# The skip projection of the graph layer moves from the prepare stage into the edge stage, and VectorE's steps in the prepare stage are reordered

**Trace summary.** The page is one execution under the profiler, slowest core; times in us unless marked ns, Lnnn a source line. Parts: engine busy times, 40 slices in busy tenths (PEclk is TensorE's granted clock), DMA queues, the critical chain, the costliest instruction groups (busy, mean ns, idle before and its releaser), DMA issues. The chain is left out here.

```text
span 3387.6 us, 51805 instructions
## 1 busy us (share of the span) xinstructions
PE 2611.1 (77%) x12660; PEld 2039.9 (60%) x12661; DVE 2516.3 (74%) x5225; ACT 1278.1 (38%) x2901; POOL 1996.0 (59%) x2065
## 2 busy tenths in 40 slices
PE   6999588889898889888888888888810160499992
PEld 3444366777777667767677777676600160499991
DVE  5888588888888888888888888888836761244444
ACT  3555044444444444444444444444300120144440
POOL 1222677777777777777777777777715407433330
PEclk8999799999999999999999999999955555799996
DMA  7443789999999998998999989988824305322226
GB/s 202 134 136 132 244 270 279 277 283 292 276 280 288 282 277 275 278 282 278 294 279 280 279 283 281 279 276 281 279 71 140 102 12 174 117 71 71 72 71 237
DMA packets 389620, 737.97 MB, mean 218 GB/s; under 512 B 53413, under 2 KB 272209, under 8 KB 376148
## 3 DMA queue, kind: packets, MB, share of 16 engines
q1 hardware_dynamic: 247780, 352.63, 35.5%
q0 software_dynamic: 120496, 364.69, 32.7%
q10 hardware_dynamic: 21312, 20.29, 1.8%
HBM read 527.38 MB, written 211.09 MB: 218 GB/s over the span
## 5 line engine op out<-in xcount | busy, mean ns | idle before, releaser
L717 POOL DMA_INDIRECT arena<-q_d,arena x832 | 799.5, 961 | 253.6 <-issue 243.9
L715 POOL DMA_INDIRECT arena<-kv_d,arena x832 | 797.6, 959 | 254.7 <-issue 244.1
L794 PE MATMUL banks<-arena 128*128 128x256 f32 x3328 | 793.1, 391 | 48.6 <-DMA arena<-in_edge_cols 30.8
L794 PEld LDWEIGHTS banks<-arena 128*128 128x128 f32 x3328 | 650.2, 198 | 144.6 <-issue 22.3
L820 PE MATMUL banks<-arena 128*128 128x273 f32 x1664 | 511.8, 436 | 44.4 <-ACT arena L927 29.6
L927 ACT ACTIVATE arena<-banks 128x273 f32<-128x273 f32 x832 | 321.0, 397 | 263.4 <-PE banks L820 244.9
L820 PEld LDWEIGHTS banks<-arena 128*128 128x128 f32 x1664 | 297.4, 203 | 196.4 <-ACT arena L927 142.8
L1049 DVE TENSOR_TENSOR arena<-arena,banks 128x1024 f32<-128x1024 f32 x208 | 252.6, 1214 | 139.1 <-DMA arena<-q_d,arena 130.3
L1540 POOL DMA_INDIRECT y_d<-arena x105 | 127.2, 1211 | 279.1 <-DVE arena L1851 267.9
L351 PE MATMUL banks<-arena 128*128 128x512 f32 x588 | 267.6, 605 | 10.2 <-ACT arena L395 4.7
L1051 DVE TENSOR_TENSOR banks<-arena,banks 128x1024 f32<-128x1024 f32 x208 | 255.6, 1229 | 7.2
(11 more groups left out here) (276 smaller groups left out, 3984.9 us busy)
## 6 DMA issues: line engine op xcount, KB each, us to landing
part_d<-arena SPq DMA_DIRECT2D x104, 1092.0 KB, 8.7
arena<-in_edge_cols SPq DMA_DIRECT2D x104, 1024.0 KB
slot_d<-arena SPq DMA_DIRECT2D x105, 136.0 KB
arena<-slot_d SPq DMA_DIRECT2D x105, 136.0 KB
arena<-kv_d,arena POOLq DMA_INDIRECT x832
arena<-q_d,arena POOLq DMA_INDIRECT x832
kv_d<-arena SPq DMA_DIRECT2D x49, 256.0 KB
arena<-y_d SPq DMA_DIRECT2D x7, 1792.0 KB, 10.0
```

The lines of the kernel that those rows point to most:

```text
L715: eng.indirect_dma_start(kv[b][:, t], None, kv_d, bass.IndirectOffsetOnAxis(src_c[b][:, t:t + 1].bitcast(I32), 0)).then_inc(done, 16)
L717: eng.indirect_dma_start(q[b][:, t], None, q_d, bass.IndirectOffsetOnAxis(dst_c[b][:, t:t + 1].bitcast(I32), 0)).then_inc(done, 16)
L794: mm = eng.matmul(E_ps[h][:, t * D:(t + 1) * D], ea[b][:, c, e:e + P], we[:, c], start=c == 0, stop=c == KD - 1)
```

**Timings so far.**

- median of three runs: 3393.49 us (3390.02 to 3398.55)
- the profiled execution, its time: 3389.53 us
- its span: 3387.6 us
- TensorE busy: 2611.1 us, 77%
- VectorE busy: 2516.3 us, 74%
- GpSimd busy: 1996.0 us, 59%
- ScalarE busy: 1278.1 us, 38%
- 40 to 340 us (prepare): TensorE, VectorE, GpSimd busy: 286.18, 263.70, 80.96 us of 300
- the same stretch: granted clock, DMA share: 0.98, 0.41
- 1500 to 1544 us (edges): TensorE, VectorE, GpSimd busy: 38.81, 38.75, 33.55 us of 44
- the same stretch: granted clock, DMA share: 0.96, 0.89

**Reference program.**

```python
def _L0_gnn_ref(x, edge_index, edge_attr, Wq, bq, Wk, bk, Wv, bv, We, Ws, bs):
    ...
    q = (x @ Wq + bq).reshape(n, H, C)
    k = (x @ Wk + bk).reshape(n, H, C)
    v = (x @ Wv + bv).reshape(n, H, C)
    e = (edge_attr @ We).reshape(-1, H, C)
    kj = k[src] + e
    alpha = jnp.einsum('ehc,ehc->eh', q[dst], kj) / jnp.sqrt(jnp.float32(C))
    # softmax over the edges of one destination, then the sum of (v[src] + e) * alpha
    ...
    out = out.reshape(n, H * C) + (x @ Ws + bs)
    return out

xn = _layernorm(x, axis=-1)
x = x + _L0_gnn_ref(xn, ...) + _L0_mix_ref(xn[None], ...)[0]
x = x + _L0_ffn_ref(_layernorm(x, axis=-1)[None], ...)[0]
```

**Change tried.** The prepare stage no longer multiplies by `Ws`: its third product has 256 columns (queries alone), VectorE adds one bias to it, and what is stored is `xb`, the input plus bias, rather than the skip sum. The edge stage loads `Ws`, multiplies the transposed normed tile by it in slot 7 of the mix, adds the product to the loaded `xb` on VectorE in slot 8, and TensorE waits for that add before it overwrites the bank in slot 9. In the prepare stage VectorE norms tile i + 1 ahead of keys and values of tile i, and the mix values and the naming of the tile change places in its order.

```diff
@@ prepare, SyncE: the stores of a tile
+                eng.wait_ge(xb_ready, i + 1)
+                eng.dma_start(xb_d[bass.ds(i * P, P), :], xb[b]).then_inc(xb_out[b], 16)
                 eng.wait_ge(kv_sb, i + 1)
                 eng.dma_start(kv_d[bass.ds(i * P, P), :], kv[b]).then_inc(stored[b], 16)
-                eng.wait_ge(xs_sb, i + 1)
-                eng.dma_start(q_d[bass.ds(i * P, P), :], qs[b][:, 0:D]).then_inc(stored[b], 16)
-                eng.dma_start(xs_d[bass.ds(i * P, P), :], qs[b][:, D:]).then_inc(stored[b], 16)
+                eng.wait_ge(q_sb, i + 1)
+                eng.dma_start(q_d[bass.ds(i * P, P), :], q[b]).then_inc(stored[b], 16)
@@ prepare, TensorE
-                products(i, b, 2, MX, mix_ps, mk_sb, 2 * i)
-                products(i, b, 0, KV[b], kv_ps, kv_sb, i - 1)
-                products(i, b, 1, QS, qs_ps, xs_sb, i)
+                products(i, b, 3, 2, MX[:], mix_ps, mk_sb, 2 * i, 1)
+                products(i, b, 0, 2, KV[b][:], kv_ps, kv_sb, i - 1, 2)
+                products(i, b, 2, 1, Q[:, 0:D], q_ps, q_sb, i, 1)
@@ prepare, VectorE
             def queries(i, b):
-                eng.wait_ge(qs_ps, i + 1)
-                eng.wait_ge(xb_ready, i + 1)
-                eng.tensor_tensor(qs[b][:, 0:D], QS[:, 0:D], b6[:, 2], ALU.add)
-                eng.tensor_tensor(qs[b][:, D:], QS[:, D:], xb[b], ALU.add).then_inc(xs_sb, 1)
+                eng.wait_ge(q_ps, i + 1)
+                eng.tensor_tensor(q[b], Q[:, 0:D], b6[:, 2], ALU.add).then_inc(q_sb, 1)
@@ prepare, VectorE, the step of a tile
                 find_tile(i, b)
                 mix_keys(i, b)
-                mix_values(i, b)
                 negative(i, b)
-                keys_values(i, b, u)
                 if not isinstance(i, int) or i < NT - 1:
                     normalise(i + 1, 1 - b, u + b)
+                keys_values(i, b, u)
+                name_tile(i, b)
                 queries(i, b)
+                mix_values(i, b)
                 feature(i, b, u)
                 if not isinstance(i, int) or i >= 1:
                     count_edges(i - 1, 1 - b, u - 1 + b)
-                name_tile(i, b)
@@ edges_and_mix, TensorE, the slots of the mix
+                elif s == 7:
+                    eng.wait_ge(y_sb[0], k + 1)
+                    for c in range(KD):
+                        mm = eng.matmul(M[:, 0:D], xnT[:, c], ws[:, c], start=c == 0, stop=c == KD - 1)
+                    mm.then_inc(skip_ps, 1)
                 elif s == 9:
                     eng.wait_ge(z_sb[0], k + 1)
+                    eng.wait_ge(skip_sb, k + 1)
                     for c in range(KD):
                         mm = eng.transpose(M[:, c * P:(c + 1) * P], z[:, c * P:(c + 1) * P], ident[:])
                     mm.then_inc(zT_ps, 1)
@@ edges_and_mix, VectorE, the slots of the mix
                 elif s == 6 and seen(k):
                     eng.wait_ge(scaled2, k)
-                    eng.wait_ge(mx_xs_in, 16 * k)
-                    eng.tensor_tensor(mx_out, mx_out, mx_xs, ALU.add).then_inc(summed, 1)
+                    eng.wait_ge(skip_sb, k)
+                    eng.tensor_tensor(mx_out, mx_out, mx_xb, ALU.add).then_inc(summed, 1)
...
+                elif s == 8:
+                    eng.wait_ge(skip_ps, k + 1)
+                    eng.wait_ge(mx_xb_in, 16 * (k + 1))
+                    eng.tensor_tensor(mx_xb, M[:, 0:D], mx_xb, ALU.add).then_inc(skip_sb, 1)
```

More of the change, by code:

```diff
@@ L137, in build @@
         xn_d = dram("xn_d", [NP, D])
-        xs_d = dram("xs_d", [NP, D])
+        xb_d = dram("xb_d", [NP, D])
         x1_d = dram("x1_d", [NP, D])
@@ L162, in build @@
                 Carve(arena, ARENA), x, dst, (src_cols, dst_cols, prev_cols),
-                (L0_gnn_Wk, L0_gnn_Wv, L0_gnn_Wq, L0_gnn_Ws, L0_mix_Wk, L0_mix_Wv),
+                (L0_gnn_Wk, L0_gnn_Wv, L0_gnn_Wq, L0_mix_Wk, L0_mix_Wv),
                 (L0_gnn_bk, L0_gnn_bv, L0_gnn_bq, L0_gnn_bs, L0_mix_bk, L0_mix_bv, L0_mix_ln2_b),
-                kv_d, q_d, xn_d, xs_d, extra_d)
+                kv_d, q_d, xn_d, xb_d, extra_d)
         stage(edges_and_mix, ident, eps, src_t, dst_t, (rank_f, first_f, name_f), state, Carve(arena, ARENA), wide,
                       dst, edge_cols, L0_gnn_We,
-                      (L0_mix_Wq, L0_mix_Wo, L0_mix_W1, L0_mix_W2), (L0_mix_bq, L0_mix_b1),
+                      (L0_mix_Wq, L0_mix_Wo, L0_mix_W1, L0_mix_W2, L0_gnn_Ws), (L0_mix_bq, L0_mix_b1),
                       (L0_mix_bo, L0_mix_ln1_g, L0_mix_ln1_b, L0_mix_b2, L0_mix_ln2_g),
-                      kv_d, q_d, xn_d, xs_d, x1_d, part_d, slot_d)
+                      kv_d, q_d, xn_d, xb_d, x1_d, part_d, slot_d)
         stage(merge, ident, Carve(arena, ARENA), (next_cols, next2_cols), part_d, extra_d)
@@ L176, in prepare @@
 def prepare(nc, sem, psum, ident, eps, src_t, dst_t, tables, state, node_f, last_i, carve, x, dst, cols, weights, biases,
-            kv_d, q_d, xn_d, xs_d, extra_d):
-    w6 = carve(6, KD, D)
+            kv_d, q_d, xn_d, xb_d, extra_d):
+    w5 = carve(5, KD, D)
     b6 = carve(7, D)
@@ L186, in prepare @@
     kv = [carve(2 * D) for _ in range(2)]
-    qs = [carve(2 * D) for _ in range(2)]
+    q = [carve(D) for _ in range(2)]
     mk = [carve(D) for _ in range(2)]
@@ L215, in prepare @@
         "pa_stats", "pa_mom", "pa_std", "pa_rstd", "xn_ready"))
[L216 to L219, removed]
+    xnT_ps, xnT_sb, kv_ps, q_ps, mix_ps, acc_done = (sem(n) for n in (
+        "xnT_ps", "xnT_sb", "kv_ps", "q_ps", "mixkv_ps", "state_added"))
+    kv_sb, xb_ready, q_sb, mk_sb, neg_sb, exp_sb, phi_sb = (sem(n) for n in (
+        "kv_sb", "xb_ready", "q_sb", "mixk_sb", "neg_sb", "exp_sb", "phi_sb"))
     stored = [sem(f"pa_stored{b}") for b in range(2)]
+    xb_out = [sem(f"xb_out{b}") for b in range(2)]
     bias_made = sem("bias_made")
@@ L227, in prepare @@
     nodes_in = [sem(f"nodes_in{b}") for b in range(2)]
-    T, KV, QS, MX, A0, A1 = (psum[0], psum[6]), (psum[1], psum[7]), psum[2], psum[3], psum[4], psum[5]
+    T, KV, Q, MX, A0, A1 = (psum[0], psum[6]), (psum[1], psum[7]), psum[2], psum[3], psum[4], psum[5]
     HALF = TILES // 2
@@ L247, in _ @@
             eng.dma_start(xt[1], x[P:2 * P, :]).then_inc(x_in[1], 16)
-            for w in (4, 5, 0, 1, 2, 3):
-                eng.dma_start(w6[:, w], weights[w].rearrange("(k p) n -> p k n", p=P)).then_inc(loaded, 16)
+            for w in (3, 4, 0, 1, 2):
+                eng.dma_start(w5[:, w], weights[w].rearrange("(k p) n -> p k n", p=P)).then_inc(loaded, 16)
             for w in range(7):
@@ L275, in _ @@
             for b in range(2):
-                eng.wait_ge(stored[b], 64 * ((NT + 1 - b) // 2))
+                eng.wait_ge(stored[b], 48 * ((NT + 1 - b) // 2))
+                eng.wait_ge(xb_out[b], 16 * ((NT + 1 - b) // 2))
             eng.wait_ge(extra_out, 16)
@@ L312, in add_x @@
                 if not isinstance(i, int) or i >= 2:
-                    hold(eng, xs_sb, i - 1, passed)
+                    eng.wait_ge(xb_out[b], 16 * u)
                 eng.tensor_tensor(xb[b], xt[b], b6[:, 3], ALU.add).then_inc(xb_ready, 1)
@@ L344, in columns, with products @@
                 mm.then_inc(xnT_ps, 1)
-            def products(i, b, n, bank, done, out_of, count):
+            def products(i, b, first, wide, bank, done, out_of, count, ring):
                 eng.wait_ge(xnT_sb, i + 1)
-                if not isinstance(i, int) or i >= (2 if n == 0 else 1):
+                if not isinstance(i, int) or i >= ring:
                     eng.wait_ge(out_of, count)
                 for c in range(KD):
-                    mm = eng.matmul(bank[:].rearrange("p (w n) -> p w n", w=2), xnT[b][:, c],
-                                    w6[:, 2 * n:2 * n + 2, c], start=c == 0, stop=c == KD - 1)
+                    mm = eng.matmul(bank.rearrange("p (w n) -> p w n", w=wide), xnT[b][:, c],
+                                    w5[:, first:first + wide, c], start=c == 0, stop=c == KD - 1)
                 mm.then_inc(done, 1)
             def step(i, b, u, state=True):
-                products(i, b, 2, MX, mix_ps, mk_sb, 2 * i)
-                products(i, b, 0, KV[b], kv_ps, kv_sb, i - 1)
-                products(i, b, 1, QS, qs_ps, xs_sb, i)
+                products(i, b, 3, 2, MX[:], mix_ps, mk_sb, 2 * i, 1)
+                products(i, b, 0, 2, KV[b][:], kv_ps, kv_sb, i - 1, 2)
+                products(i, b, 2, 1, Q[:, 0:D], q_ps, q_sb, i, 1)
                 if not isinstance(i, int) or i < NT - 1:
@@ L371, in _ @@
             mm.then_inc(ends_ps, 1)
-            eng.wait_ge(loaded, 6 * 16)
+            eng.wait_ge(loaded, 5 * 16)
             eng.wait_ge(ends_sb, 1)
@@ L424, in normalise @@
                 if not isinstance(i, int) or i >= 2:
-                    eng.wait_ge(stored[b], 64 * u)
+                    eng.wait_ge(stored[b], 48 * u)
                 eng.tensor_scalar(xn[b], xt[b], mom[b][:, 0:1], rstd, ALU.subtract, ALU.mult).then_inc(xn_ready, 1)
```

(18 more changed lines are left out.)

**Estimate beforehand.** The prediction took VectorE to bound the prepare stage and the gathers to pace the edge stage. It summed 3393.5 - 34 + 7 = 3366 us, between 3350 and 3386.

**Effect.** Run time went down by 0.51%.

The kernel takes 3376.88 us (median of five runs, 3371.97 to 3378.32) against 3393.49 us (five runs of the kernel before, 3388.53 to 3398.55): ratio 0.9949, 95% interval 0.9935 to 0.9964, so it is faster by 16.6 us.

The account below looks back on a forecast made before the run.

Parts of the forecast that it names:

- the skip product leaving: Prepare stage: the change takes 0.90 us from TensorE, which could then run at 5.41 us a tile instead of 6.31.
- adds nothing more: Prepare stage: the earlier norm takes the transposes off the edge of TensorE's round, with no further gain.
- A tile at 5.6 us, 34 us in all: Prepare stage: 5.6 us a tile, bound by VectorE, a gain of 0.7 us on each of 49 tiles, 34 us.
- 5.57 and 0.1 us: Prepare stage: VectorE's round less one add, 5.57 us, plus about 0.1 us as the minimum follows at once on its add.
- The edge stage pays 7 us, through the add ahead of the naming of the gathers: Edge stage: the new VectorE add stands ahead of naming the next gathers, charged 0.15 us on each of 49 tiles, 7 us.
- VectorE's slack takes most of TensorE's delay: Edge stage: TensorE's transposes come some 2.7 us later; VectorE's 2.24 us of gather waits per two groups should absorb most.
- The way named for a slower kernel: Edge stage: late transposes of softmax weights exceed VectorE's slack, 1.3 us per pair of groups, 64 us, 3423 us; slower: 0.05.
- The sum: Whole kernel: 3393.5 us less 34 us in the prepare stage plus 7 us in the edge stage, 3366 us.

**Why the kernel got 16.6 us faster and not 27.**

The main cause: a tile of the prepare stage takes 5.81 us instead of 6.31, which brings the first gather of the edge stage forward by 25.4 us. It takes both parts of the change: the products of a tile fall from 5.41 to 4.56 us, and VectorE's new order takes the next tile's norm out of a wait for the current tile's keys and values. The edge stage takes 11.0 us of it back through a wait that the change puts on TensorE.

- **The shorter product pays, but not by itself.** The forecast gave the prepare stage's gain to the skip product leaving, and said of the earlier norm that it "adds nothing more". This step failed. With the projection moved and VectorE's old order the first gather came only 9.2 us earlier and the kernel took 3395.70 us, no gain. With the new order alone the first gather came 16.1 us later and the kernel took 3407.88 us. Together they give 25.4 us. The old order has a ring, a chain that leads from one tile to the next: the keys-and-values product, its add, the norm, the transposes and the next products. With the projection moved it is 6.13 us long, and the shorter last product does not touch it. The new order cuts that ring. It also puts the mix values behind the last product's adds, and TensorE waits for them: with the long product that ring is about 6.5 us (an estimate, 5.41 us of products and 1.13 us of adds), with the short one about 5.4 us (4.56 and 0.80 us). The exchanges that make up the new order were not run one by one, so it stays open whether the norm's move with the mix values left early would do better.
- **A tile at 5.6 us, 34 us in all.** The mechanism, bound by VectorE, was right, and the size off: 5.81 us and 25.4 us. The missing term is a collision with GpSimd: a VectorE instruction that runs beside one of GpSimd takes longer. The last step of the edge count takes 0.714 us beside GpSimd's lookup of a tile's nodes, where it took 0.345 us before. With GpSimd's lookup later, VectorE's minimum in the mix keys was hit instead, and a tile stayed at 5.83 us. With GpSimd's add cut to 8 columns as well a tile took 5.58 us. That this is the forecast's 5.6 is in part luck: its own terms, 5.57 and 0.1 us, come to 5.67 us and 31 us in all, and the 5.58 us is the mean of tiles of 5.41 and 5.73 us, the longer one with an idle time of 0.19 us at the turn of the loop that the forecast left out.
- **The edge stage pays 7 us, through the add ahead of the naming of the gathers.** Measured were 11.0 us, and the mechanism named was the wrong one, so that the size came near was luck. With the add of the same size at the same place, but TensorE not waiting for it, the stage took 2137.1 us against 2136.7 before the change and 2147.7 after it. So VectorE's time was free, and the loss is TensorE's wait before it may overwrite the shared bank (38.1 us in 28 waits). The product's own time was not the loss either, as that kernel makes it at full size. With the product cut to one column instead the stage took 2154.9 us, but at a lower granted clock, 0.93 against 0.96, so that run does not measure the product.
- **VectorE's slack takes most of TensorE's delay.** Right: its wait for gathers went from 130.3 to 41.6 us, while its wait for the softmax weights grew from 3.4 to 93.6 us, and the stage grew by 11.0 us only. The way named for a slower kernel, late transposes of the softmax weights, is real, but most of it was carried.
- **The sum.** 25.4 us gained, 11.0 us and 2.0 us lost is 12.4 us between the two profiled executions (spans of 3387.6 and 3375.2 us). The medians differ by 16.6 us; the profiled execution of the kernel before, 3389.53 us, lies 4.0 us under its median. The forecast time was 3366 us, the measured 3376.88 us: the prepare stage gave 8.6 us less than the 34 us, the edge stage took 4.0 us more than the 7 us, and 2.0 us are the spread of the rest.

**What to carry to other kernels.**

Before a cut on one engine is counted as a gain, follow the ring from one round to the next through the other engines in their program order: a cut outside the ring is worth only what the next ring leaves, and a reordering that looks worthless or harmful by itself can be what releases it. When work moves into a stage with slack, ask first which engine must now wait for it before it may reuse a buffer or a bank; the work itself may be free and that wait not. And when an instruction that releases GpSimd moves, look at what VectorE will be doing beside it.

**What the runs showed of the hardware.**

- **An instruction of GpSimd holds VectorE up, but only in some of its instructions.** VectorE's step with two inputs in SBUF took 0.71 us instead of 0.34 beside a GpSimd indirect DMA of 1.01 us, and a comparison of two SBUF inputs 0.85 us instead of 0.28; each ended 0.2 us behind GpSimd's instruction. A minimum of one SBUF input took up to 0.72 us instead of 0.29 beside a GpSimd add. An add of a PSUM and an SBUF input that ran beside the same GpSimd add kept its 0.42 us. The Trainium skill, "SBUF — State Buffer", section "SBUF: two separate sides", says that the two engines share a port pair as an "exclusive lock", taken by VectorE when an instruction has two SBUF inputs, against a GpSimd instruction that reads SBUF, or runs in a two-port mode, and that whichever starts first has it for its whole instruction. The trace agrees on which instructions are held up, with the numbers above, but not on the whole instruction: in the kernel after, between 60 and 300 us, the same comparison began 0.04 us behind the start of the indirect DMA (median of 41 tiles) and kept its 0.28 us.
- **TensorE's clock can take back what a shorter product saves.** With the skip product cut to one column, the granted clock of the whole execution was 0.875 to 0.883 in all ten runs, against 0.885 to 0.894 in the 25 runs of the four kernels with the full product and TensorE's wait for its add. The kernel took 3389.16 us, where the full change took 3376.88 us, and TensorE's busy time in the edge stage was 1896.6 us, within the 1881.2 to 1901.8 us of those four. In the kernel after, the granted clock was 1.00 (2.4 GHz) from 1504 to 1509 us, in which TensorE was busy for 3.98 of 5 us, with waits of 1.02 and 0.47 us up to 1509.6 us; from 1510 to 1519 us it was 0.62, so mostly the lower level (1.2 GHz), and the sixteen passes of the projection took 5.10 us instead of 3.62. The kernel with the product cut shows the same 0.62 there, and 5.72 us for these passes. Why its clock is the lower one is not shown.
